# A fused vision block: the ninth mix tile as one plain product, the recurrence setup moved, and two small terms on other engines

**Trace summary.** How to read it: one execution, slowest core, us unless ns; L and a number is a source line. 1 busy time by engine, 2 the same in 40 slices (tenths; PEclk the granted TensorE clock), 3 DMA queues, 4 the chain that set the end, 5 groups by cost and what they waited for, 6 DMA issues and landing times.

```text
span 874.8 us, 20408 instructions
## 1 busy us (share of the span) xinstructions
PE 830.6 (95%) x6593; PEld 489.4 (56%) x6593; DVE 699.8 (80%) x1477; ACT 458.7 (52%) x891; POOL 350.8 (40%) x346
## 2 busy tenths in 40 slices
PE   2778899999999999999999999999999999999986
PEld 1545555665566556655665565555665565655542
DVE  6598887888788878887788778877887787878973
ACT  4344554656465646564555465555555555555433
POOL 4244444334433443344334433443344433433320
PEclk9799999999999999999999999999999999999999
DMA  6312112210221022202220222022201220100000
GB/s 133 79 22 46 30 32 53 54 35 19 52 52 37 15 52 52 44 8 52 52 47 12 46 52 52 11 42 52 52 12 40 52 52 11 45 10 12 12 12 21
DMA packets 131417, 34.21 MB, mean 39 GB/s; under 512 B 124559, under 2 KB 131255, under 8 KB 131383
## 3 DMA queue, kind: packets, MB, share of 16 engines
q1 hardware_dynamic: 129318, 33.18, 17.9%
q10 hardware_dynamic: 2064, 0.60, 0.4%
HBM read 27.33 MB, written 6.42 MB: 39 GB/s over the span
## 4 chain that ended last, share of the span: by engine, by line
PE 86%; DVE 8%; issue 2%; POOL 1%; ACT 1%; ACTq 1%; DMA 0%; DVEq 0%; POOLq 0%
PE bank L1361 78%; PE bank L1473 4%; PE bank L1481 3%; DVE gated L1109 2%; PE bank L1500 1%; PE bank L1532 1%; ACT gate L698 1%; DVE z L1025 0%; DVE w_st L997 0%; POOL rstd L539 0%; DVE z L1206 0%; ACTq L620 0%; DMA w_convC<-in_L_tok_W_dram 0%; DVE hsum L1068 0%; DVE ssum L1077 0%
## 5 line engine op out<-in xcount | busy, mean ns | idle before, releaser
L698 ACT ACTIVATE gate<-bank,b2col 128x448 f32<-128x448 f32 x252 | 146.1, 636 | 149.3 <-PE bank L1361 137.7
L752 ACT ACTIVATE z<-bank,c1col 128x448 f32<-128x448 f32 x224 | 129.2, 638 | 131.5 <-PE bank L1361 131.5
L1361 PE MATMUL bank<-z,w_l 64*64 64x448 f32 (+1 forms) x1344 | 192.2, 552 | 2.2 <-DVE z L1188 1.6
L1188 DVE SCALAR_TENSOR_TENSOR z<-bank,nc2col,wbs 128x448 f32<-128x448 f32 x224 | 140.7, 677 | 43.4 <-PE bank L1361 43.3
L1361 PEld LDWEIGHTS bank<-z,w_l 64*64 64x64 f32 (+1 forms) x1344 | 56.6, 133 | 88.2 <-issue 71.9
L1361 PE MATMUL bank<-xn,w_l 64*64 64x448 f32 x896 | 102.5, 545 | 0.9 <-ACT z L752 0.6
L1109 DVE SCALAR_TENSOR_TENSOR gated<-gate,xa 128x448 f32<-128x448 f32 x162 | 98.5, 631 | 2.8 <-ACT gate L698 2.4
L533 POOL TENSOR_TENSOR rstd<-varr,halfpow 112x8 f32<-112x8 f32 x28 | 47.4, 1694 | 119.2 <-DVE varr L1084 119.2
L1361 PE MATMUL bank<-gated,w_mixA 128*64 128x448 f32 x448 | 95.2, 545 | 0.0
L546 POOL TENSOR_TENSOR h2c<-h,csts 128x448 f32<-128x448 f32 x28 | 32.0, 1142 | 142.4 <-ACT csts L723 142.4
L1361 PE MATMUL bank<-h_hi,w_gate_hi 64*128 64x448 f32 (+1 forms) x252 | 58.6, 418 | 4.8 <-ACT gate L698 4.5
(11 more groups left out here) (225 smaller groups left out, 1613.6 us busy)
## 6 DMA issues: line engine op xcount, KB each, us to landing
out_dram<-ostage SPq DMA_DIRECT2D x56, 112.0 KB
xa<-in_x_dram SPq DMA_DIRECT2D x54, 112.0 KB, 2.9
xc<-in_x_dram SPq DMA_DIRECT2D x52, 112.0 KB, 2.8
xc<-in_x_dram SPq DMA_DIRECT2D x52, 110.0 KB, 2.8
xb<-in_x_dram SPq DMA_DIRECT2D x52, 110.0 KB, 2.8
z<-in_x_dram SPq DMA_DIRECT2D x4, 112.0 KB, 3.1
z<-in_x_dram SPq DMA_DIRECT2D x4, 110.0 KB, 3.2
w2raw<-in_L_tok_W_dram ACTq DMA_DIRECT2D x2, 144.0 KB, 3.1
```

Of the source, the lines that this page charges most:

```text
L698: nc.scalar.activation(gate[:, k % 4, :], g, ACT.Tanh, bias=b2col[:, k:k + 1], scale=0.5)\
L752: nc.scalar.activation(z1[:, k, :], g, ACT.Relu, bias=c1col[:, k // 2:k // 2 + 1])\
L1188: V.scalar_tensor_tensor(z2[:, k, :].rearrange("p (b x) -> p b x", b=NB), g.rearrange("p (b x) -> p b x", b=NB), nc2col[:, k % 2, k // 2:k ...
L1361: return nc.tensor.matmul(dst, lhsT, rhs, start=start, stop=stop, skip_group_check=True)
```

**Timings so far.**

| | value |
|---|---|
| time, median of 3 runs (lowest to highest) | 876.56 us (876.38 to 876.68) |
| the profiled execution: its time, its span | 876.82 us, 874.8 us |
| busy share: TensorE, VectorE, ScalarE, GpSimd | 95%, 80%, 52%, 40% |
| TensorE busy 0 to 100 us | 68.2 us |
| TensorE busy 300 to 700 us, granted clock | 400.00 us, 1.00 |
| granted clock 20 to 30 us, 30 to 40 us | 0.80, 0.69 |
| one pass of the loop (same product, one pass to the next) | 28.91 us |
| first split conv result (GpSimd) done | 23.2 us |
| last VectorE copy of the turned output weights done | 27.5 us |
| longest waits of TensorE | 12.9 us for the constants, 6.8 us for VectorE's output weights, 3.2 us for a gate of ScalarE |

**Computes.**

```python
t = unfold3x3(x)                                   # 9 taps x 64 channels for each position
h1 = relu(t @ W1 + b1)
s = sigmoid(h1 @ W2 + b2)                          # 576 gates for each position
h = (t * s) @ W3 + b3                              # the "mix"
# linear recurrence over the 3136 positions of an image, 128 complex states
A = exp(-exp(nu_log) + 1j * exp(theta_log))
u = layernorm(h) @ (B * exp(gamma_log)).T
state[n] = A * state[n - 1] + u[n]
h = h + real(state @ C.T) + layernorm(h) @ D.T
# eight experts, mixed by one softmax for each position (mean over the images)
v = layernorm(h)
w = softmax(mean_over_images(v) @ Wr + br)
z1 = relu(bn1(v @ W1e + b1e)); z2 = relu(bn2(z1 @ W2e + b2e))
out = h + sum_e w[e] * (z2 @ Wo[e] + bo[e])
```

**Change tried.** The ninth mix tile becomes one plain float32 product of `w_mixB` and `gated[8]`; the copies that split tile and weights are gone. The router bias leaves TensorE: it is spread once over the positions and added on VectorE in every pass. The scale of the first expert layer leaves the weights and becomes the scale operand of ScalarE's ReLU, so one of two spreading products and the scaling of `w_l1` go. The recurrence products move from ahead of the first gates into pass 1, behind them, and VectorE makes the tables that follow in parts within passes 1 and 2. TensorE does twelve products of 64 columns on a matrix of ones ahead of everything else. The orders of the passes of all four engines are written anew; left out below are declarations, the filling and draining orders of VectorE, the draining order of TensorE and the orders of ScalarE and GpSimd. Of these, in the loop, GpSimd now takes the low part of the conv result behind the split of the next input and the chunk sums, and ScalarE takes the first square ahead of the fifth gate and the conv result ahead of the eighth.

```diff
@@ -501,11 +498,7 @@
             def mix_weights():
 
                 pool.wait_ge(mix_in, 16 * loads["mix"])
-                nc.gpsimd.tensor_scalar(w_mixB[:], w_mixB[:], 0.5, None, ALU.mult).then_inc(mixb_ready, 1)
-                pool.wait_ge(mixb_ready, 1)
-                nc.gpsimd.tensor_copy(w_mixB_hi[:], w_mixB[:]).then_inc(mixb_ready, 1)
-                pool.wait_ge(mixb_ready, 2)
-                nc.gpsimd.tensor_tensor(w_mixB_lo[:], w_mixB[:], w_mixB_hi[:].bitcast(F32), ALU.subtract).then_inc(mix_halved, 1)
+                nc.gpsimd.tensor_scalar(w_mixB[:], w_mixB[:], 0.5, None, ALU.mult).then_inc(mix_halved, 1)
                 nc.gpsimd.tensor_scalar(w_mixA[:], w_mixA[:], 0.5, None, ALU.mult).then_inc(mix_halved, 1)
 
...
-                def last_gated_low():
-                    if valid(a):
-                        after(pool, g8_split, a)
-                        nc.gpsimd.tensor_tensor(gated8_lo[:], gated[:, 8, :], gated8_hi[:].bitcast(F32), ALU.subtract)\
-                            .then_inc(g8lo_ready, 1)
...
-                def last_gated_high():
-                    if valid(a):
-
-                        after(act, gated_ready, a, 9)
-                        after(act, mix_part, a - 1, 9)
-                        nc.scalar.copy(gated8_hi[:], gated[:, 8, :]).then_inc(g8_split, 1)
...
-                        nc.scalar.activation(z1[:, k, :], g, ACT.Relu, bias=c1col[:, k // 2:k // 2 + 1])\
+                        nc.scalar.activation(z1[:, k, :], g, ACT.Relu, bias=c1col[:, k // 2:k // 2 + 1],
+                                             scale=acol[:, 0, k // 2:k // 2 + 1])\
                             .then_inc(z1_ready, 1)
...
+            dve.wait_ge(ct_turned, 1)
+            V.tensor_copy(ct[:, 0, :], bank[2][:, 0:C])
+            V.tensor_copy(ct[:, 2, :], bank[2][:, C:2 * C])
+            V.tensor_scalar(ct[:, 1, :], bank[2][:, C:2 * C], -1.0, None, ALU.mult).then_inc(ct_ready, 1)
+            dve.wait_ge(ct_ready, 1)
...
-            dve.wait_ge(ct_turned, 1)
-            V.tensor_copy(ct[:, 0, :], bank[2][:, 0:C])
-            V.tensor_copy(ct[:, 2, :], bank[2][:, C:2 * C])
-            V.tensor_scalar(ct[:, 1, :], bank[2][:, C:2 * C], -1.0, None, ALU.mult).then_inc(ct_ready, 1)
-            dve.wait_ge(ct_ready, 1)
...
-                V.tensor_copy(w_lag[:], bank[B_HO][:, 0:T * C].rearrange("p (k c) -> p k c", k=T))
+                V.tensor_copy(w_lag[:], bank[B_T][:, 0:T * C].rearrange("p (k c) -> p k c", k=T)).then_inc(lag_copied, 1)
...
-                for k in range(2 * NQ):
-                    V.tensor_scalar(adiag[:, k, :], ident, acol[:, k // NQ, k % NQ:k % NQ + 1], None, ALU.mult)
+                for k in range(NQ):
+                    V.tensor_scalar(adiag[:, k, :], ident, acol[:, 1, k:k + 1], None, ALU.mult)
...
+                V.tensor_copy(br_all[:].rearrange("p r e -> p (r e)"), bank[B_HO][0:WW, C:C + 2 * NE])
                 for k, hf in enumerate(halves):
                     V.tensor_scalar(w_cst[:, hf], bank[B_HO][0:32, 0:C], pmask[:, k:k + 1], None, ALU.mult)
-                dve.wait_ge(arow_made, 2)
+                dve.wait_ge(arow_made, 1)
                 V.tensor_tensor(w_l2[:].rearrange("p q k -> p (q k)"), w_l2[:].rearrange("p q k -> p (q k)"),
-                                bank[B_FY][:], ALU.mult)
-                V.tensor_tensor(w_l1[:], w_l1[:], bank[B_M][:], ALU.mult).then_inc(factors_made, 1)
-
-            def recurrence_tables():
-
-                chunk_input_weights()
-                output_weights()
-                rotation_table()
-
-            between = {1: recurrence_tables, 2: batch_norm_factors}
...
-                        V.tensor_reduce(lmax[:], lg, AX_X, ALU.max).then_inc(lmax_ready, 1)
+                        V.tensor_tensor(lgb[:], lg, br_all[:], ALU.add).then_inc(lgb_ready, 1)
+                        after(dve, lgb_ready, dd)
+                        V.tensor_reduce(lmax[:], lgb[:], AX_X, ALU.max).then_inc(lmax_ready, 1)
                         after(dve, lmax_ready, dd)
-                        V.tensor_tensor(lsub[:].rearrange("p (r e) -> p r e", r=2), lg, middle(lmax[:], 2, NE), ALU.subtract)\
+                        V.tensor_tensor(lsub[:].rearrange("p (r e) -> p r e", r=2), lgb[:], middle(lmax[:], 2, NE), ALU.subtract)\
                             .then_inc(lsub_ready, 1)
...
+                def lag_weights_once():
+                    if isinstance(it, int) and it == 1:
+                        lag_weights()
+
+                def input_weights_once():
+                    if isinstance(it, int) and it == 1:
+                        chunk_input_weights()
+
+                def rotation_table_once():
+                    if isinstance(it, int) and it == 2:
+                        rotation_table()
+
+                def output_weights_once():
+                    if isinstance(it, int) and it == 2:
+                        output_weights()
+
+                def norm_factors_once():
+                    if isinstance(it, int) and it == 2:
+                        batch_norm_factors()
...
-                else:
-                    gating(0)
-                    softmax_max()
-                    centre(0, b)
-                    gating(1)
-                    gating(2)
-                    softmax_sum()
-                    gating(3)
-                    softmax_reciprocal()
-                    softmax_weights()
-                    gating(4)
-                    weights_high()
-                    gating(5)
-                    channel_sums(0, b)
-                    variance(0, b)
-                    carry()
-                    gating(6)
-                    gating(7)
-                    gating(8)
-                    weights_low()
-                    spread_weights()
-                    second_residual()
-                    centre(1, y)
-                    between_weights()
-                    normalise(0, b)
-                    expert(0)
...
+                else:
+                    softmax_max()
+                    lag_weights_once()
+                    centre(0, b)
+                    gating(0)
+                    channel_sums(0, b)
+                    softmax_sum()
+                    softmax_reciprocal()
+                    softmax_weights()
+                    rotation_table_once()
+                    input_weights_once()
+                    gating(1)
+                    weights_high()
+                    weights_low()
+                    gating(2)
+                    gating(3)
+                    gating(4)
+                    spread_weights()
+                    gating(5)
+                    variance(0, b)
+                    gating(6)
+                    gating(7)
+                    normalise(0, b)
+                    norm_factors_once()
+                    second_residual()
+                    gating(8)
+                    centre(1, y)
+                    expert(0)
+                    expert(1)
+                    channel_sums(1, y)
+                    variance(1, y)
+                    expert(2)
+                    carry()
+                    normalise(1, y)
+                    expert(3)
+                    output_weights_once()
+                    chunk_rotation()
+                    expert(4)
+                    expert(5)
+                    expert(6)
+                    expert(7)
+                    router_sums()
+                    chunk_scan()
+                    finish()
+                    state_rotation()
+            drive(dve, body, {2: batch_norm_columns, 3: expert_factors})
...
+            pe.wait_ge(pads_zeroed, FILLS)
+            for _ in range(12):
+                nc.tensor.matmul(bank[0][:, TOK:512], onesq[:], onesq[:, 0:512 - TOK], start=True, stop=True,
+                                 skip_group_check=True)
             pe.wait_ge(consts_in, 16 * loads["consts"])
...
-            def recurrence_weights():
+            def lag_products():
 
                 pe.wait_ge(g_ready, 1)
                 pe.wait_ge(ct_ready, 1)
                 for k in range(T):
-                    o = bank[B_HO][:, C * k:C * k + C]
...
-                for cc in range(2):
-                    for k in range(T // 2):
-                        ins = nc.tensor.transpose(bank[G_TURNED[cc]][:, NS * k:NS * k + NS],
-                                                  g_in[:, cc, 2 * k:2 * k + 2, :].rearrange("p k c -> p (k c)"), ident)
-                    ins.then_inc(win_turned, 1)
-                pe.wait_ge(gate_low, 1)
+            def input_turns(cc):
+
+                if cc == 1:
+                    pe.wait_ge(lag_copied, 1)
+                for k in range(T // 2):
+                    ins = nc.tensor.transpose(bank[G_TURNED[cc]][:, NS * k:NS * k + NS],
+                                              g_in[:, cc, 2 * k:2 * k + 2, :].rearrange("p k c -> p (k c)"), ident)
+                ins.then_inc(win_turned, 1)
...
```

(145 more changed lines are left out.)

103 lines of the change are left out of this document (31 added, 72 removed).

**Estimate beforehand.** TensorE was taken as the bound in steady passes (28.91 us each); 6.5 us from 26 passes, 6 us from the start and 1.5 us from the dropped spreading product make 14 us, so 862.5 us, range 855 to 869 us.

**Effect.** Run time went up by 0.6%.

The kernel got slower: 881.87 us (median of 4 runs, 881.5 to 882.94) against 876.57 us, a ratio of 1.006 with a 95% interval of 1.0048 to 1.0072. The profiled span went from 874.8 to 879.9 us.

| | before | after | difference |
|---|---|---|---|
| input products of pass 6 start | 174.31 us | 176.49 us | +2.2 |
| of pass 25 | 723.64 us | 728.35 us | +4.7 |
| mean of the 19 passes between | 28.91 us | 29.05 us (28.96 and 29.14 in turn) | +0.14 |
| end of the span | 874.8 us | 879.9 us | +5.1 |

A forecast was written before the change was run, and what follows sets the result against it.

The forecast's parts named there:

- ScalarE was taken to set nothing in the loop: Steady passes: the copies that split the ninth tile leave ScalarE and GpSimd, which were said to set nothing there.
- A pass was to lose 0.25 us: Steady passes, TensorE: 0.25 us less a pass from all loop changes, times 26 passes, 6.5 us.
- The bias product: Router bias product leaving TensorE in each pass: 0.20 us from its start to the start of the next work.
- The plain ninth product was put at no change: Ninth mix tile on TensorE: one plain full product should cost the same as the three products' 0.78 us.
- The new orders were put at 0.05 us: Loop: grouping the mix products and other changes of order may give 0.05 us more a pass.
- The start was to gain 7.5 us: Start: 6 us from earlier first gates and conv products at full clock, 1.5 us from the dropped spreading product.
- The 6 us: Start: 6 us from first gates needing only the split convolution result, and from conv products at full clock.
- the wait of 6.8 us: Start: TensorE waits 6.79 us for the turned output weights, which VectorE copies last, before the first gates at 33.63 us.
- The dropped spreading product was to save 1.5 us at the start: Start: 1.5 us from dropping the product that spread the first layer's scale.
- Part of the 6 us was to come from conv products at full clock: Start: conv products at full clock share the expected 6 us with the earlier gates; no separate size given.
- The strongest rival, 884 us: VectorE's channel sums and softmax precede the second gating; TensorE waits 0.9 us in 24 passes, 21.6 us back; slower 0.06.
- The forecast of 0.81 us: Ninth mix tile: plain product's cost, taken from four input products of half its columns in 1.62 us, 0.81 for two.

**Why the prediction was wrong.**

The forecast was 862.5 us, faster; the kernel took 881.87 us against 876.57 us. The main cause is the scale operand of the expert ReLUs on ScalarE, worth 5.2 us, and the second the new start, worth 4.8 us. Three kernels split the whole:

- The new orders of loop and draining, the plain ninth product and the bias on VectorE, with start and scale as before: 871.87 us, 4.7 us faster than before.
- The new start on top of these: 876.67 us, 4.8 us given back.
- The scale operand on top: 881.87 us, 5.2 us more, of which the loop has 7.0 us (0.37 us in each of 19 passes) and the draining passes 1.1 us, less 2.75 us that the dropped spreading product saves at the start.

These are medians; two of the ten runs behind the 876.67 us took 874.1 us. The shares hold for this order of adding: with the loop orders of before the scale operand costs 0.18 us a pass and not 0.37, and it was not run with the old start.

Point by point:

- **ScalarE was taken to set nothing in the loop, and its new scale operand got no price.** This step failed, and it is the main cause. One ReLU of 128x448 went from 638 to 723 ns, and with the scale back in the weights it took 633 ns. The Trainium skill says, on the page "ScalarE: Activation LUTs", section "What ACT_TABLE_LOAD costs", that each per-partition pointer operand adds about 93 ns to an activation; the trace agrees with 85 to 90 ns. ScalarE is busy for half the span, but each ReLU stands between two products of TensorE: it frees a PSUM bank and makes the next product's input. Four of them in a row took 2.58 us against 2.21, and TensorE's second-layer products took up to 0.98 us from start to start against 0.80. The rest came round through two more engines. GpSimd splits the next input behind ScalarE's part of that split, which stands behind the ReLUs, and so made the low part of the conv result 0.18 us later, relative to the first gate product of the pass. VectorE's scan of the recurrence ran beside it and took 1.56 us against 1.38; its gatings ended 0.20 us later, and the stretch of the mix products was 0.19 us longer. This chain is read from the traces; no run changed GpSimd's part in it alone.
- **A pass was to lose 0.25 us.** Without the scale operand it lost 0.23 us (28.91 to 28.68), so the sum held, but not its terms. The bias product gave 0.19 us with the orders of before, as forecast (0.20). The plain ninth product was put at no change and cost 0.15 us more than the three products that it replaced. The new orders were put at 0.05 us and gave 0.17 us (28.85 to 28.68). They give this only without the scale operand, and nothing with it (29.02 with the old orders, 29.05 with the new). The scan goes with that: in the old orders it takes 1.32 us with the operand and without, in the new ones 1.56 us with it and 1.38 without.
- **The start was to gain 7.5 us: 6 us because the first gates no longer wait for the tables of the recurrence, and 1.5 us from the dropped spreading product.** The 6 us failed too. The first gates did start 9.4 us earlier, at 24.22 us, but pass 2 began at 46.80 us against 46.62. The 22.6 us of pass 1, from its first gates to those of pass 2, hold 9.6 us more than before, read from start to start: gates and conv 3.7 us (a wait of 2.28 us for the split of the next input on GpSimd, and the low clock), the recurrence products 3.1 us, the third to ninth mix products 1.7 us longer, waiting for gatings, and the turned input weights 1.1 us. Other waits followed: 4.35 us for the batch-norm tables that VectorE now makes in one block behind the rotation table in pass 2, and 2.81 us for row norms in pass 3. The last operation of the batch-norm tables that TensorE waited for starts at 69.18 us, and at 69.04 us before: what TensorE had gained ahead of it went into the wait. The row norms were late by one VectorE product of 112x512, which took 2.73 us against 0.68 as the median of its 28, while GpSimd split the next input beside it:

```profile
92.03 2.73 DVE L1064 TENSOR_TENSOR xnt<-hcent,rstd 112x512 f32<-112x512 f32 x1 [1.20 <-POOL rstd L532]
```

  From 20 to 175 us TensorE's listed waits are 17.1 us before and 15.6 us after. And the clock was lower behind them: between 60 and 120 us 0.90 of full speed was granted, against 0.97 before. The two kernels that differ in the start alone show the loss in the same place. With the new start the recurrence's input products of pass 2 began 2.2 us earlier (62.58 against 64.82 us) and those of pass 4 6.4 us later (120.92 against 114.52 us); between them TensorE did as much work (351 and 349 records) with 8.3 us of waits at a granted clock of 0.88, against 4.1 us at 0.97. The longest waits from 20 to 175 us (waiting engine and line, releaser: us in total, times, longest) were:

```profile
PE bank L1361 <- DVE ct L983: 6.8, 1, 6.8
PE bank L1361 <- ACT gate L698: 4.5, 7, 3.2
PE bank L1361 <- DVE ehalf_r L1043: 2.5, 1, 2.5
```

```profile
PE bank L1358 <- DVE ehalf_r L1018: 4.3, 1, 4.3
PE bank L1491 <- DVE xnt L1064: 2.8, 1, 2.8
PE bank L1358 <- POOL h_lo L561: 2.5, 1, 2.5
PE bank L1358 <- POOL xb_lo L517: 2.3, 1, 2.3
PE bank L1491 <- DVE xnt L1060: 2.0, 1, 2.0
```

  The first fence is of before, the second of after. The forecast counted the wait of 6.8 us as removed and did not ask what would end last instead.
- **The dropped spreading product was to save 1.5 us at the start.** It saved 2.75 us at the start, by the kernel that put it back.
- **Part of the 6 us was to come from conv products at full clock.** With the twelve products on a matrix of ones the first conv still ran at 0.57 us a product to 20.29 us; without them to 20.24 us, and the time was 882.07 us. They gained nothing.
- **The strongest rival, 884 us, named VectorE's new order as what would hold TensorE up.** The side was right and the mechanism was not, so that its 884 us came near 881.87 is luck: with the loop orders of before in the new kernel the time was 882.96 us, no lower. VectorE's gatings do hold ScalarE up (23.0 us of waits from 300 to 700 us), but they do so in the kernel with the shorter pass as well. What they cost TensorE, 0.19 us a pass, is there only with the scale operand: without it the same orders give the shorter pass.

Not settled is which part of the new start costs the 4.8 us. The 9.1 us in pass 1 that VectorE sat idle until it could copy TensorE's recurrence products are not most of it: with them removed the mix products of pass 1 were 1.6 us shorter and the whole 0.7 us, within the uncertainty. The twelve products on a matrix of ones are no part of it that the time shows. That the tables' place in pass 2, GpSimd's work beside VectorE and the low clock behind the waits make up the rest was read from the traces and not tried by itself.

**What to carry to other kernels.**

An engine at half load can still set the pace when its operation hands a bank or an operand back to the busy one: price each change to such an operation by its count per pass, a new per-partition operand included. When a wait at the start is taken away, follow the chain to what ends last next, and look at whether the waits that remain are single long ones: here the granted clock was 0.50 from 69.5 to 75.6 us, behind the wait of 4.35 us, and 0.79 from 94.9 to 103 us, behind that of 2.81 us. When several changes come as one, build the kernel with each left out; here a kernel 0.5% faster than before lay inside one that was 0.6% slower.

**What the runs showed of the hardware.**

- A scale read from a column costs a ScalarE activation of 128x448 85 to 90 ns beside one with the bias column alone (723 ns against 633 and 638).
- The plain float32 product of 128x128 by 448 columns takes 0.86 to 0.87 us from start to start, and 0.15 us more with its surroundings than three float32r products in a high and a low part (0.78 us). The forecast of 0.81 us came from products of 224 columns.
- Twelve products of 64 columns on a matrix of ones, from 6.87 us on, did not speed up the first conv: behind 2.58 us of idle time its products took 0.57 us from 15.54 us to 20.29 us, as they did without them. Nor did they settle the clock of the first gates, told by the granted clock from 24.2 to 24.7 us and its two levels (1.2 and 2.4 GHz): it was 1.00, the upper, in the kernel after and 0.50, the lower, without the twelve products, but also 0.50 in two other kernels that have the twelve products and the same start up to there.
- Some VectorE operations that ran beside a GpSimd product took longer: a product of 112x512 2.73 us against 0.68 in the median, two products of 128x8 in the batch-norm tables 1.16 and 1.05 us against 0.17 for the next one, and the scan of 128x464 1.56 us against 1.38 where it met GpSimd for 0.18 us less. A gating that ran beside GpSimd at 80.18 us kept its 0.56 us.
